# A graph-attention layer on one core: wide GpSimd normalization, TensorE work ahead of the identity, one block scored on TensorE, and the stores' wait moved

**Profiler page.** How to read it: one execution, slowest core, us unless ns; L and a number is a source line. 1 busy time by engine, 2 the same in 40 slices (tenths; PEclk the granted TensorE clock), 3 DMA queues, 4 the chain that set the end, 5 groups by cost and what they waited for, 6 DMA issues and landing times.

```text
span 403.8 us, 8256 instructions
## 1 busy us (share of the span) xinstructions
PE 366.4 (91%) x3094; PEld 297.3 (74%) x3094; DVE 297.2 (74%) x600; ACT 306.8 (76%) x361; POOL 47.8 (12%) x94
## 2 busy tenths in 40 slices
PE   0588689889999999999999999999999999999980
PEld 0355569778788888788888888888888888888860
DVE  4875866999899999887857665766656666565782
ACT  1575856988888988889888889889698696977840
POOL 0870350200400300202000002002000000000000
PEclk9998969999999999999999999999999999999995
DMA  8996799999997869996576576667667595901021
GB/s 225 409 409 213 241 333 346 365 340 360 318 389 253 289 208 313 361 297 215 183 249 199 178 240 220 199 183 241 207 210 223 157 309 160 284 2 52 2 80 53
DMA packets 82871, 96.03 MB, mean 238 GB/s; under 512 B 3344, under 2 KB 70032, under 8 KB 82832
## 3 DMA queue, kind: packets, MB, share of 16 engines
q1 hardware_dynamic: 82400, 95.43, 71.4%
q10 hardware_dynamic: 432, 0.07, 0.1%
HBM read 93.39 MB, written 2.10 MB: 236 GB/s over the span
## 4 chain that ended last, share of the span: by engine, by line
PE 83%; ACT 5%; issue 4%; DVE 3%; DMA 2%; POOL 1%; POOLq 0%; DVEq 0%
PE ps L700 42%; PE ps L682 30%; PE ps L716 6%; PE ps L617 2%; DMA slots<-in_adj 2%; ACT high L581 2%; PE ps L610 1%; DVE low L802 1%; ACT product_T L504 1%; PE ps L627 1%; PE ps L670 1%; ACT hT L516 1%; ACT mask L584 1%; ACT hw L526 0%; ACT u_wide L520 0%
## 5 line engine op out<-in xcount | busy, mean ns | idle before, releaser
L802 DVE TENSOR_TENSOR low<-ps,high 128x1024 fp32r<-128x1024 f32 x128 | 156.0, 1222 | 70.9 <-ACT high L581 69.2
L581 ACT ACTIVATE high<-ps 128x1024 fp32r<-128x1024 f32 x128 | 131.0, 1024 | 52.9 <-PE ps L682 52.7
L682 PE MATMUL ps<-ident,slots 128*128 128x128 f32 x1088 | 146.1, 278 | 4.7 <-DVE low L802 3.8
L584 ACT ACTIVATE mask<-high 128x1024 int8<-128x1024 f32 x128 | 135.4, 1058 | 4.0
L682 PEld LDWEIGHTS ps<-ident,slots 128*128 128x128 f32 x1088 | 117.3, 141 | 5.7 <-DVE low L802 4.1
L700 PE MATMUL ps<-high,G_high 128*128 128x512 f32 x256 | 112.4, 439 | 2.2 <-DVE G_low L857 2.2
L700 PE MATMUL ps<-low,G_high 128*128 128x512 f32 x256 | 101.6, 397 | 0.0
L700 PE MATMUL ps<-high,G_low 128*128 128x512 f32 x256 | 101.2, 395 | 0.0
L793 DVE SCALAR_TENSOR_TENSOR selected<-slots,u_wide 128x512 bf16<-128x512 f32 (+1 forms) x100 | 80.1, 842 | 8.5 <-issue 7.0
L716 PEld LDWEIGHTS ps<-cols,mask 128*128 128x128 fp8e4 x1088 | 36.8, 96 | 35.8 <-issue 34.6
L700 PEld LDWEIGHTS ps<-low,G_high 128*128 128x128 f32 x256 | 48.4, 189 | 11.4
(11 more groups left out here) (80 smaller groups left out, 156.4 us busy)
## 6 DMA issues: line engine op xcount, KB each, us to landing
slots<-in_adj SPq DMA_DIRECT2D x170, 512.0 KB, 5.7
product_T<-in_x SPq DMA_DIRECT2D x4, 512.0 KB, 6.6
x_out<-in_x SPq DMA_DIRECT2D x8, 256.0 KB, 5.7
out<-x_out SPq DMA_DIRECT2D x8, 256.0 KB, 2.5
W_aug<-in_L_gnn_W ACTq DMA_DIRECT2D x1, 64.0 KB, 2.8
a_sb<-in_L_gnn_a ACTq DMA_DIRECT2D x2, 0.5 KB, 4.8
```

Of the source, the lines that this page charges most:

```text
L581: nc.scalar.activation(high[:, s, :], ps[:, pair:pair + 2, :].rearrange("p b n -> p (b n)"), ACT.Copy).then_inc(first_read, 1)
L584: nc.scalar.activation(mask[:, s, :], high[:, s, :].bitcast(FP32), ACT.Sign).then_inc(act_masked, 1)
L682: tr = nc.tensor.transpose(ps[:, pair + j, to:to + P], chunk_block(stage, j, k), ident[:, :])
L802: nc.vector.tensor_tensor(low[:, s, :], ps[:, pair:pair + 2, :].rearrange("p b n -> p (b n)"), high[:, s, :].bitcast(FP32), ALU.subtract). ...
```

**Timings so far.**

| what | before |
|---|---|
| median of 3 runs | 405.31 us (404.70 to 408.64) |
| the profiled execution | 405.56 us; span 403.8 us |
| mean granted clock of TensorE | 0.977 |
| busy: TensorE, its weight loads | 366.4 us, 297.3 us |
| busy: VectorE, ScalarE, GpSimd | 297.2, 306.8, 47.8 us |
| moved by DMA | 96.03 MB, mean 238 GB/s |

**Reference program.**

```python
h = jnp.maximum(_layernorm(x, axis=-1), 0.0)      # x: 4096 x 128
hw = h @ W                                        # 128 x 128
pos = (adj > 0); neg = (adj < 0)
h_plus, h_minus = pos @ hw, neg @ hw
e_plus  = leaky_relu((h_plus @ a1 + h_minus @ a2)[:, 0], 0.2)
e_minus = leaky_relu((h_minus @ a1 + h_plus @ a2)[:, 0], 0.2)
scores = where(adj > 0, e_plus[None, :], -9e15)
scores = where(adj < 0, e_minus[None, :], scores)
out = x + softmax(scores, axis=1) * adj @ hw
```

**Modification.** GpSimd normalizes groups 1, 2, 3, 5, 6 and 7, each by two passes over four tiles (subtract the mean, multiply by the reciprocal deviation) where it did 1, 3, 6 and 7 by one pass per tile; ScalarE keeps groups 0 and 4. ScalarE and TensorE take the groups' transposes, widened `u` and projections in another order, with the projections 2 to 7 last. TensorE starts with 26 matmuls of `ones` whose result is not read. Block (1,3) is the only `m` block; (1,4), (1,5) and (2,4) are scored on VectorE with their rows' other blocks (85 loads as before; 40 product groups where 44 were; 70 scoring steps where 64 were). SyncE waits for the stores behind its branch on the flag, or inside it.

```diff
@@ -70,32 +70,31 @@
 
 
 LOADS = """
-s040:0 k00:1 k01:2 s042:3 d022:4 d020:5 s041:6 s043:7 m15:4 l10:5 m14:0 d162:3 m13:6 k11:1 k12:7
-l20:5 d160:3 l21:0 m24:4 d262:6 b25:5 k23:3 l30:0 k22:4 d360:6 d260:5 l31:2 l32:1 d362:0 l41:2 k34:5
-l40:1 k44:6 b35:4 l42:0 l50:7 k33:2 l43:1 l51:4 k45:0 l53:1 d460:2 d462:3 k55:1 l61:2 l54:7 b57:3
-l52:4 k56:7 l60:3 l62:6 l65:4 l63:5 k66:3 l71:2 l76:1 l64:5 k67:4 l05:6 l70:2 l75:0 l72:2 l73:5
-l74:2 l16:1 k77:0 l06:2 l02:3 l03:5 l17:2 l04:6 l14:4 l07:2 l35:6 l27:5 l15:1 l37:0 l26:7 l25:3
-l57:1 l13:2 l24:3 l46:4 l47:5 l36:3
+k00:0 s041:1 k01:2 d022:3 d020:4 s040:5 s042:6 s043:7 m13:3 k11:4 l10:1 k22:5 k12:6 s142:7 s141:0
+s140:1 s143:3 l20:7 l21:0 k23:1 s241:3 s243:7 s242:0 l30:2 s240:3 l31:4 l32:7 l50:2 k34:0 d360:4
+l42:3 d362:7 l41:6 k33:5 b35:4 l40:6 l43:7 k45:3 k56:6 l61:4 d462:7 d460:1 l51:5 l52:7 l53:2 k44:1
+l54:5 k55:7 l60:2 b57:5 l63:0 l65:1 l62:5 k67:2 l64:1 k66:0 l71:5 l72:1 l02:5 l75:3 l73:1 l76:4
+l70:1 l74:3 l27:4 k77:1 l05:3 l04:7 l16:6 l37:5 l07:0 l25:3 l15:4 l35:2 l03:4 l06:1 l17:0 l46:4
+l14:2 l47:0 l13:1 l26:7 l36:4 l24:6 l57:2
 """
 
 
 
 PRODUCTS = """
-00 10 14 15 13 20 21 24 01 11 30 31 32 22 12 41 40 42 43 33 23 53 50 51 54 44 52 34 60 61 55 63 65
-62 71 45 70 64 72 76 75 74 66 73 06 05 67 17 04 03 16 77 56 02 15 07 25 14 27 24 26 47 35 36 13 46
-37 57
+00 10 13 20 21 01 11 30 31 32 12 22 41 42 40 43 23 33 50 51 52 53 54 34 44 60 65 63 62 64 71 45 72
+61 73 75 76 70 74 55 56 02 66 05 27 67 15 77 07 03 35 17 06 04 46 16 14 13 24 25 36 47 26 37 57
 """
 
 
 
 VECTOR_ORDER = """
-SSSSSSSS SSSSSSSS ELLGSLSL PSSSSSSL PELGLSLS SSSLPLSL SPLLSLPS LSELLSGS LSLSPLLS LPSLSPLL SLSLSELS
-GLSLSLLP SLSPLLSL PSLSELSL GSLSLLSL SLPSLLPL LPELGPLL SLSLLPLL PLLLSSLL LPLLPLLP LLPLLPEL GLLLLSSL
-LLPLLPLL PELGLLLP LLPLLPOL LLPLLLPL LPLLPOLP LLPLLLPL LPOLPLLL LLLLPLLP OLLLPLLL PLLPOLPL OOPO
+SSSSSSSS SSSSSSSS ELLSGSLS SPLSSSSS SSSSSPEL LGSLSLSL SLPLSSPL LSLPSLSL SELSGLSL SPLLSLPS LSLPLSSL
+SLSELLGS LSLSPLLS LPSLSLPL LLSSELLG SLSLSLSL SPLLSEPL GLPLLSLS LLLSSLLL LLPLLPLL PLLPLLPE LGLLLLLL
+SSLLLPEL GLLLPLLP LLPLLPLL PLLPLLPO LPLLLOLP LLPLLLPL LLLPLLPO LLLLLLPL LOLPLLPL LLPLLPOL PLOOPO
 """
 
 
-G_BEFORE_CHUNK = (2, 12, 25, 36, 47, 57, 79, 91)
+G_BEFORE_CHUNK = (2, 8, 19, 31, 43, 50, 71, 81)
 
 
 X_AGAIN_AFTER = 44
@@ -213,6 +212,7 @@
         ident = sb("ident", [P, P])
         ones = sb("ones", [P, P])
         flag = sb("flag", [P, 1], INT32)
+        stored = [ctx.enter_context(nc.semaphore(f"stored{s}")) for s in range(OUTS)]
     return S
 
 
@@ -304,6 +304,7 @@
         warm_ready = sem("warm_ready")
         ident_zero = sem("ident_zero")
         const_ready = sem("const_ready")
+        ones_ready = sem("ones_ready")
         wT_done = sem("wT_done")
         wT_copied = sem("wT_copied")
         wa_done = sem("wa_done")
@@ -312,6 +313,7 @@
         var_ready = sem("var_ready")
         std_ready = sem("std_ready")
         norm_ready = sem("norm_ready")
+        centred = sem("centred")
         xn_ready = [sem(f"xn_ready{g}") for g in range(NG)]
         hT_done = sem("hT_done")
         hT_copied = sem("hT_copied")
@@ -345,9 +347,9 @@
         row_bad = sem("row_bad")
         all_bad = sem("all_bad")
         x_again = [sem(f"x_again{s}") for s in range(OUTS)]
-        stored = [sem(f"stored{s}") for s in range(OUTS)]
-
-        NORM_POOL = (1, 3, 6, 7)
+        stored = S.stored
+
+        NORM_POOL = (1, 2, 3, 5, 6, 7)
 
         FREE_QUAD = 1
 
@@ -417,25 +419,27 @@
                         load_x_again(output)
             for output in stores:
                 store(output)
-            for s in range(OUTS):
-                sp.wait_ge(stored[s], 16 * len(outputs[s::OUTS]))
 
         @block.gpsimd
         def _(pool):
             nc.gpsimd.memset(ident[:, :], 0.0).then_inc(ident_zero, 1)
-            nc.gpsimd.memset(ones[:, :], 1.0).then_inc(const_ready, 1)
+            nc.gpsimd.memset(ones[:, :], 1.0).then_inc(ones_ready, 1)
             pool.wait_ge(ident_zero, 1)
             nc.gpsimd.affine_select(out=ident[:, :], in_=ident[:, :], compare_op=ALU.not_equal, fill=1.0,
                                     base=0, pattern=[[-1, P]], channel_multiplier=1).then_inc(const_ready, 1)
             nc.gpsimd.memset(units[:, :], MASK_UNIT)
             for g in NORM_POOL:
                 pool.wait_ge(norm_ready, 1 if (g + 1) * GRP <= HALF else 2)
-                for t in range(g * GRP, (g + 1) * GRP):
-                    done = nc.gpsimd.tensor_scalar(xn[:, t, :], xn[:, t, :], mv[:, t, 0:1], rstd[:, t:t + 1],
-                                                   ALU.subtract, ALU.mult)
-                done.then_inc(xn_ready[g], 1)
-
-            pool.wait_ge(const_ready, 2)
+                tiles = slice(g * GRP, (g + 1) * GRP)
+                nc.gpsimd.tensor_tensor(xn[:, tiles, :], xn[:, tiles, :],
+                                        mv[:, tiles, 0].unsqueeze(2).to_broadcast([P, GRP, F]), ALU.subtract)\
+                    .then_inc(centred, 1)
+                pool.wait_ge(centred, NORM_POOL.index(g) + 1)
+                nc.gpsimd.tensor_tensor(xn[:, tiles, :], xn[:, tiles, :],
+                                        rstd[:, tiles].unsqueeze(2).to_broadcast([P, GRP, F]), ALU.mult)\
+                    .then_inc(xn_ready[g], 1)
+
+            pool.wait_ge(ones_ready, 1)
 
             def split_u(h):
 
@@ -533,37 +537,32 @@
             act.wait_ge(wa_done, 1)
             nc.scalar.activation(W_aug[:, F:F + 2], ps[:, 7, 0:2], ACT.Copy).then_inc(wa_copied, 1)
             act.wait_ge(wa_copied, 1)
-            act.wait_ge(const_ready, 2)
+            act.wait_ge(ones_ready, 1)
             nc.scalar.activation(wa_wide[:, :], ones[:, :], ACT.Copy, scale=W_aug[:, F:F + 1]).then_inc(wa_widened, 1)
             copy_hT(0)
-            normalize(2, range(0, 2))
+            copy_hT(1)
             root(1)
             copy_u(0)
-            copy_hT(1)
-            normalize(2, range(2, GRP))
+            copy_hT(2)
             copy_u(1)
-            copy_hT(2)
             copy_hT(3)
+            copy_u(2)
             normalize(4)
-            copy_u(2)
             copy_u(3)
+            copy_hT(4)
             copy_hw(0)
-            copy_hw(1)
-            normalize(5)
-            copy_hT(4)
             copy_hT(5)
             copy_u(4)
+            copy_hT(6)
             copy_u(5)
-            copy_hT(6)
+            copy_hw(1)
+            copy_hT(7)
             copy_u(6)
-            copy_hw(2)
-            copy_hT(7)
-            copy_hw(3)
             copy_u(7)
 
             act.wait_ge(warm_ready, 2)
             nc.scalar.activation(warm[:, 1:2], warm[:, 0:1], ACT.Exp)
-            for g in range(4, NG):
+            for g in range(2, NG):
                 copy_hw(g)
 
             for q in range(QUADS + 1):
@@ -596,7 +595,11 @@
 
         @block.tensor
         def _(pe):
-            pe.wait_ge(const_ready, 2)
+
+            pe.wait_ge(ones_ready, 1)
+            for _ in range(26):
+                nc.tensor.matmul(ps[:, 7, 0:P], ones[:, :], ones[:, :], start=True, stop=True)
+            pe.wait_ge(const_ready, 1)
             pe.wait_ge(w_loaded, 48)
             nc.tensor.transpose(ps[:, 6, 0:F], W_aug[:, 0:F], ident[:, :]).then_inc(wT_done, 1)
             pe.wait_ge(wT_copied, 1)
@@ -629,27 +632,25 @@
                 mm.then_inc(hw_done, 1)
 
             transpose_xn(0)
+            transpose_xn(1)
             pe.wait_ge(wa_widened, 1)
             widen_u(0)
-            transpose_xn(1)
+            transpose_xn(2)
             widen_u(1)
-            transpose_xn(2)
             transpose_xn(3)
             widen_u(2)
             widen_u(3)
             project(0)
+            transpose_xn(4)
             project(1)
-            transpose_xn(4)
             transpose_xn(5)
             widen_u(4)
+            transpose_xn(6)
             widen_u(5)
-            transpose_xn(6)
+            transpose_xn(7)
             widen_u(6)
-            project(2)
-            project(3)
-            transpose_xn(7)
             widen_u(7)
-            for g in range(4, NG):
+            for g in range(2, NG):
                 project(g)
 
             pe.wait_ge(u_wide_copied, NG)
@@ -961,6 +962,9 @@
         @block.sync
         def _(sp):
             with sp.If(flagged(sp)):
+
+                for s in range(OUTS):
+                    sp.wait_ge(S.stored[s], 16 * len(range(s, T // QT, OUTS)))
                 sp.dma_start(x_sb[:, :, :], x_rows[:, :, :]).then_inc(g_x, 16)
                 with sp.Fori(0, T) as i:
                     sp.wait_ge(g_rowused, i + 1)
```

**Forecast.** The prediction took TensorE as busy nine tenths or more from about 60 us, with VectorE as busy until about 160 us. Gains of 5 + 4 + 2 = 11 us gave 394 us, range 387 to 402 us.

**After the run.** The edit saved 0.7% of the run time.

| | before | after |
|---|---|---|
| median | 405.03 us (11 runs, 401.61 to 408.64) | 401.93 us (11 runs, 401.05 to 403.69) |
| ratio after / before | | 0.993, 95% interval 0.9903 to 0.9957 |
| profiled execution; span | 405.56; 403.8 us | 403.69; 401.9 us |

The account below looks back on a forecast made before the run.

Parts of the forecast that it names:

- the new orders: From about 60 us on: fewer blocks scored on TensorE, more on VectorE; 5 us of 8.6 us counted as gained.
- the start: Until the first row of blocks is scored: GpSimd's wide passes finish six groups near 26 us; 4 us gained.
- the end: After the last result and flag: the last store's landing, some 2.3 us, runs beside the branches; 2 us gained.
- TensorE's spared work: Three blocks less transposed and masked for scores alone: 48 transposes and mask products at 178 ns together, 8.6 us.
- VectorE's extra scoring: Eight wide passes more, less four narrow ones and four postings of products: an estimated 4 us more where VectorE is full.
- The strongest objection in the forecast: VectorE's added scoring delays scores, TensorE idles over 8.6 us: 410 us; slower by over 1% was given 0.05.

**Why the prediction was right in its direction and wrong in its size.**

The measured time, 401.93 us, is 0.993 (0.9903 to 0.9957) of before: some 3 us gained where 11 us were forecast as 5 (the new orders of loads, products and VectorE's steps) + 4 (the start) + 2 (the end). That the time still lies at the far end of the range of 387 to 402 us is luck, as one of the three terms had the wrong sign.

**Main cause: the new orders, which were to bring 5 us, cost about 5 us.** With everything else changed and the old orders of loads, products and VectorE steps put back, the kernel took 397.0 us, 0.980 (0.975 to 0.985) of before. The new orders alone, with everything else as before, gave 407.24 us, 1.0037 (1.000 to 1.0073): no gain there either. The forecast took TensorE's spared work, three blocks or 8.6 us, as time gained, since TensorE was busy nine tenths or more from 60 us on, and discounted it for VectorE's extra scoring. The step that failed is the first half: busy was read as bound. (The page before also showed eight tenths, not nine, from 70 to 90 us.) The spared stages lay where TensorE had little else to do until the second row of blocks had its scores. Before, it ran them at one per 1.1 us between 64 and 71 us, and the scores came at 73.2 us; after, it waited 5.5 us for one load, had its granted clock at 0.66 between 60 and 80 us, and the scores came at 73.2 us again, although those of the first row came 2.2 us earlier (45.5 instead of 47.7 us). With the old orders and the new start they came at 67.9 us.

**What made the second row late** is the place of several steps in their queues, VectorE's more than the load's. After the change VectorE worked without a gap from 57.0 to 70.5 us: eight wide scoring passes, up to 68.0 us, where the old orders have four, and then four narrow passes that the third row needs. Behind these it waited 1.2 us more for TensorE's mask products, which a load held up. Block (2,0) was loaded into a slot that had to be scored first, by a queue that had to wait for block (1,3); TensorE, in its fixed order, had that load's transposes ahead of the mask products that the second row's scores need. Moving this load ahead, in exchange with that of block (2,2), left the time at 0.9876 (0.9824 to 0.9927), since VectorE then waited for block (2,2). With the four narrow scoring passes of that block also moved behind the second row's scores, these came at 68.9 us and the kernel took 398.87 us, 0.9817 (0.9778 to 0.9856): 4.6 us of the loss came back through the two moves together. Even so TensorE idled 6.6 us up to 70.3 us, behind VectorE's eight passes, in the hole that the old orders fill with scoring on TensorE: the 8.6 us do not come out of the time. The strongest objection in the forecast, VectorE's added scoring delaying the scores and TensorE idling for more than it was spared, was the right mechanism, with a load as a further cause (TensorE was idle for 8.4 us between 60 and 80 us, for 1.7 with the old orders); the gains at both ends kept the sum below 405 us. The amount of VectorE's work by itself is not enough: six more wide passes on VectorE in the old orders, four of them ahead of the second row's scores, made these 1.1 us later and gave 0.9865 (0.9807 to 0.9923), an added cost of some 2.6 us that the intervals do not settle. The forecast also had no term for the granted clock: behind the wait, three groups of eight transposes took 1.94 to 1.97 us instead of 1.07 us. That is an estimated 2.7 us, of which some fell into VectorE's own delay.

**The start: 4 us forecast, some 5.6 us found** (0.9939 with the stores' wait moved alone, 0.980 with the start changed as well; the intervals leave some 2.4 us either way). The size is about right, but not by the way it was reasoned. The forecast took GpSimd's wide passes to end near 26 us, and VectorE's scoring of the first row as needing some 20 us. The passes ended at 28.2 us, later than the 27.5 us of before, and they held up that scoring: narrow passes that follow each other at 0.61 us alone came at 1.45 us beside them. So the first row's scores came only 2.2 us earlier. With the old orders the second row's scores came 5.3 us earlier than in before, and 3.9 us earlier than with the stores' wait moved alone. There the loads ran earlier (313 GB/s instead of 228 between 40 and 50 us) and TensorE's granted clock was higher (0.98 instead of 0.83 between 50 and 60 us); which of the two made the gain grow was not tried apart, nor what the unread matmuls add. At the flag the lead over the kernel with the wait moved alone was 3.8 us, and 2.9 us more lay behind the flag, so part of the 5.6 us is not the earlier scores.

**The end: 2 us forecast, 2.5 us found** with the stores' wait moved alone, 403.24 us or 0.9939 (0.9904 to 0.9973). That term was right in its size (the interval leaves 1.1 to 3.9 us). How it comes about is less plain: from flag to end it was 7.4 us before, 5.8 us with the wait moved alone, and 3.5 us in the full change, but also 5.3 us in a kernel with the old wait and the new orders. All six kernels with the new start and the moved wait have 2.8 to 3.5 us there, so the moved wait is not alone in shortening this stretch. These are single executions; what else acts there is open.

The terms together: 2.5 + 5.6 - 5.3 = 2.8 us. This sum is no test of them, as the last two are worked out from the ratios of the same three kernels.

**What to carry to other kernels.**

A busy engine is not yet the bound: before counting spared work as time, look at what the next dependent step waits for while that work runs, and whether anything else is ready to take its place. In a kernel with fixed in-order queues, one load or one pass in the wrong place holds up everything that stands behind it in every engine's order, and moving it can hand the wait to the next queue, so follow a named milestone (here the second row's scores) rather than the wait. Test a bundle of changes by its parts: here one part took back what another had gained, and the sum looked like a change of the tail alone.

**What the runs showed of the hardware.**

VectorE's scoring passes read two tensors in SBUF, and they and GpSimd's normalization passes slow each other, with the loser depending on GpSimd's form. Beside GpSimd's wide passes with two tensors, VectorE's 512-wide passes went from 0.61 to 1.45 us start to start, and GpSimd's from 1.04 to about 1.4 us. Beside GpSimd's narrow passes with one tensor and per-partition scalars, VectorE kept its 0.61 us (0.70 us at most), and GpSimd's passes went from 0.79 us up to 3.5 us. The Trainium skill, page "SBUF — State Buffer", section "Who interferes with whom", states that VectorE's second pair of SBUF ports is GpSimd's own and is locked, not shared out. The trace agrees that one engine mostly stands still while the other goes on: beside the wide passes one pass of each engine came every 1.45 us, where alone they take 0.61 and 1.04 us.

TensorE's granted clock fell to the lower of its two levels behind the long waits here: eight transposes took 1.94 us right behind the 5.5 us wait, 1.97 us behind a wait of 6.6 us, and 1.07 us at the full clock. From 60 to 80 us the mean granted clock was 0.66 after the change, with 8.4 us idle, and 1.00 with the old orders, with 1.7 us idle.
